# Moments, powers and scatters at other steps, results added on VectorE ahead of the attention, and maxima reduced over two banks and one bank in turn

**Profile.** How to read it: one execution, slowest core, us unless ns; L and a number is a source line. 1 busy time by engine, 2 the same in 40 slices (tenths; PEclk the granted TensorE clock), 3 DMA queues, 4 the chain that set the end, 5 groups by cost and what they waited for, 6 DMA issues and landing times.

```text
span 1047.7 us, 13956 instructions
## 1 busy us (share of the span) xinstructions
PE 756.4 (72%) x4418; PEld 439.2 (42%) x4418; DVE 563.5 (54%) x1150; ACT 519.4 (50%) x877; POOL 468.9 (45%) x612
## 2 busy tenths in 40 slices
PE   3313398988862688888887888788888638988870
PEld 2212156878751233333332332233323315887760
DVE  6223233434322778887876787578871613343334
ACT  4221222544431378787877866586776301444430
POOL 8747300556564133434344427744542630465660
PEclk9999999999995589998988989798988869999995
DMA  7301200222205000000000001100110121222218
GB/s 235 104 32 59 76 23 23 71 83 79 83 25 161 0 2 12 18 7 18 6 18 3 16 7 51 41 7 15 35 34 21 43 70 30 74 81 80 75 49 240
DMA packets 69519, 55.13 MB, mean 53 GB/s; under 512 B 12828, under 2 KB 62751, under 8 KB 69446
## 3 DMA queue, kind: packets, MB, share of 16 engines
q1 hardware_dynamic: 60358, 36.38, 12.4%
q0 software_dynamic: 9088, 17.86, 4.7%
HBM read 29.14 MB, written 24.53 MB: 51 GB/s over the span
## 4 chain that ended last, share of the span: by engine, by line
PE 49%; DVE 12%; issue 11%; POOL 9%; ACT 8%; another core or an unknown queue 8%; DMA 1%; SPq 1%; DVEq 0%; POOLq 0%; ACTq 0%
PE psum L691 7%; PE psum L626 7%; PE psum L597 7%; PE psum L602 6%; DVE neg_max L1135 6%; PE psum L651 5%; ACT probs L809 4%; PE psum L662 3%; PE psum L573 3%; PE psum L583 3%; PE psum L570 2%; POOL slot_rows L1216 2%; PE psum L488 2%; ACT zrow L734 2%
## 5 line engine op out<-in xcount | busy, mean ns | idle before, releaser
L1135 DVE TENSOR_REDUCE neg_max<-psum 128x1 f32<-128x512 f32 x512 | 334.0, 685 | 101.9 <-PE psum L662 84.7
L809 ACT ACTIVATE probs<-psum 128x1024 f32<-128x1024 f32 x256 | 255.5, 1027 | 89.0 <-PE psum L651 76.5
L662 PE MATMUL psum<-k_stack,q_parts 32*128 32x512 f32 x512 | 141.1, 545 | 43.2 <-DVE neg_max L1135 40.8
L1223 POOL DMA_INDIRECT result_rows<-yrow,zslot x80 | 79.5, 994 | 160.5 <-ACT yrow L785 137.9
L691 PE MATMUL psum<-probs,v_pad 128*32 128x512 f32 x1024 | 149.8, 659 | 0.2
L651 PE MATMUL psum<-q_full,k_stack 32*128 32x512 f32 x512 | 130.1, 517 | 27.2 <-ACT probs L809 19.6
L1091 DVE TENSOR_TENSOR work<-work,psum 128x512 f32<-128x512 f32 x110 | 74.4, 687 | 135.4 <-PE psum L583 49.7
L1216 POOL DMA_INDIRECT slot_rows<-zrow,slot x128 | 124.2, 971 | 50.1 <-issue 36.5
L651 PEld LDWEIGHTS psum<-q_full,k_stack 32*128 32x128 f32 x512 | 50.6, 197 | 171.8 <-ACT probs L809 98.3
L770 ACT ACTIVATE work<-psum 128x512 f32<-128x512 f32 x110 | 65.6, 598 | 92.6 <-PE psum L570 51.6
L1294 POOL TENSOR_TENSOR q_parts<-q_first,q_round 128x512 fp32r<-128x512 f32 x32 | 40.8, 1274 | 148.9 <-ACT q_first L817 148.8
(11 more groups left out here) (185 smaller groups left out, 960.3 us busy)
## 6 DMA issues: line engine op xcount, KB each, us to landing
zrow<-result_rows SPq DMA_DIRECT2D x32, 256.0 KB, 4.8
zslot<-slot_rows SPq DMA_DIRECT2D x40, 144.0 KB
probs<-slot_rows SPq DMA_DIRECT2D x38, 144.0 KB
slot_rows<-padrow SPq DMA_DIRECT2D x17, 144.0 KB, 2.6
x<-in_x SPq DMA_DIRECT2D x8, 256.0 KB, 3.9
slot_rows<-zrow,slot POOLq DMA_INDIRECT x128
acc<-acc SPq DMA_DIRECT2D x64, 32.0 KB
acc<-recip SPq DMA_DIRECT2D x32, 64.0 KB
```

The lines of the kernel that those rows point to most:

```text
L662: mm(bank(M_BANK[m % 3]), q_parts[rows, u % 2, qt * P:(qt + 1) * P], k_stack[rows, u % HI, :], start=True, stop=True).then_inc(m_filled, 1)
L809: nc.scalar.activation(probs[:, k % PRING, 2 * jp:2 * jp + 2, :], psum[:, b:b + 2, :], ACT.Exp, scale=float(DH) ** -0.5).then_inc(s_freed, 1)
L1135: reduce(neg_max[:, u % 2, qt, j:j + 1], bank(M_BANK[m % 3]), AX.X, ALU.max, negate=True).then_inc(m_freed, 1)
L1223: nc.gpsimd.indirect_dma_start(d["yd"], bass.IndirectOffsetOnAxis(ap=slots_of(n)[:, b, ROW_ID:ROW_ID + 1].bitcast(U32), axis=0), yrow[:, n ...
```

**Timings so far.**

- median of the timed runs: 1059.26 us
- profiled execution, and its span: 1049.61 us, 1047.7 us
- busy in the span: PE, DVE, ACT, POOL: 756.4, 563.5, 519.4, 468.9 us
- first maximum and last exponential of the attention, about: 335.7 and 797 us
- reduction of a maximum, DVE, 128x512 from PSUM, x512: 685 ns each in the mean
- exponential, ACT, 128x1024 from PSUM, x256: 1027 ns each
- reduction of 128x96 to 128x12 in SBUF, DVE: 0.23 us
- addition of one set of results: DVE, POOL (128x512): 0.69 us, 1.27 us
- power of 12 columns, POOL: 2.28 us
- an indirect store of the scatter, POOL: about 0.97 us, and 0.3 us between two

**Computes.**

```python
def attention(queries, keys, values):                 # 16 heads of width 8
    q, k, v = (relu(a @ W.T + b) for a, W, b in ...)
    score = einsum('bhsd,bhtd->bhst', qh, kh) / sqrt(8)
    a = einsum('bhst,bhtd->bhsd', softmax(score), vh)
    return transpose(a, (0, 1, 3, 2)).reshape(q.shape) + queries

def ffn(x):                                           # 8 experts, the best 2 of each token
    probs = softmax(layernorm_affine(x) @ gate_w.T)
    w = normalised top-2 weights of probs
    out = swiglu(x, shared)
    for e in range(8):
        out = out + w[:, e] * swiglu(x, expert[e])
    return out

x = queries                                           # (16, 256, 128)
x = x + 0.5 * ffn(layernorm(x))
x = x + attention(layernorm(x))
x = x + 0.5 * ffn(layernorm(x))
```

**Change tried.** Four things. The maxima are reduced five times per unit over two neighbouring banks at once and six times over one (11 instructions instead of 16), in the banks 5, 6, 7, with the waits of TensorE worked out per tile; the order of the two S events and of the four M of a step is turned. All additions of the first feed-forward's results (CB) move from POOL, one group inside each of six groups of the attention, to VectorE ahead of the first maximum. The powers are cut into BR and BR2 and, with the scatters, go to chosen steps of a unit (`quiet`), at most one per step; the scatters and the last BR that no longer fit go behind the attention. The moments of the second routing stand five steps instead of two behind POST.

```diff
-        S_BANK, ACC_BANK, M_BANK = (0, 2), 4, (6, 7, 5)
+        S_BANK, ACC_BANK, M_BANK = (0, 2), 4, (5, 6, 7)
...
-        AT = {"LN": 2, "RECIP": 3, "Z": 3, "YT": 5, "POST": 7, "CB": 11}
+        AT = {"LN": 2, "RECIP": 3, "Z": 3, "YT": 5, "POST": 7}
...
-        M_ORDER = (2, 3, 0, 1)
+        S_FIRST, S_LAST = 1, 0
...
+        def quiet(k):
+            return k + {0: 1, 1: 0, 2: 0, 3: 2}[k % KB]
+
+        late = []
         for n in range(PER_PHASE, len(BATCHES) - 1):
             groups = BATCHES[n][1]
             for g in groups:
-                k = fill(behind_m, 4 * (posted[g] + 2), moments(1, [g])) // 4
-            k = fill(behind_m, 4 * k, variance_of(n)) // 4 + 1
-            at_end[k].append(("BR", n))
+                k = fill(behind_m, 4 * (posted[g] + 5), moments(1, [g])) // 4
+            k = quiet(fill(behind_m, 4 * k, variance_of(n)) // 4 + 1)
             if n == len(BATCHES) - 2:
                 break
+            at_end[k].append(("BR", n))
+            at_end[quiet(k + 1)].append(("BR2", n))
...
-            for m, ev in enumerate(scatters(n)):
-                at_end[k + 1 + m].append(ev)
+            for ev in scatters(n):
+                k = quiet(k + 1)
+                (at_end[k] if k < NK else late).append(ev)
...
-            out = [("S", k, 0)] + halves[0] + ([behind_s[2 * k]] if behind_s[2 * k] else [])
+            out = [("S", k, S_FIRST)] + halves[0] + ([behind_s[2 * k]] if behind_s[2 * k] else [])
...
-            if r == AT["CB"] and g + 2 < NG:
-                out += [("CB", g + 2)]
...
-        attention = [("CB", 0)] + [("MOM", 0, t) for t in range(GT)] + [("LN", 0), ("CB", 1), ("Z", 0), ("YT", 0), ("PROJ", 0), ("PROJ", 1)]
+        attention = [("CB", 0)] + [("MOM", 0, t) for t in range(GT)] + [("LN", 0), ("Z", 0), ("YT", 0), ("PROJ", 0), ("PROJ", 1)]
+        attention += [("CB", g) for g in range(1, NG)]
...
-        second = spread_z(m) + turns(m, False) + ...
+        second = late + [("BR", m), ("BR2", m)] + spread_z(m) + turns(m, False) + ...
...
+        def bank_of(m):
+            u, p = divmod(m, 16)
+            if p == 15:
+                return M_BANK[2 * (u % 2)]
+            return M_BANK[(p + u % 2) % 3]
+
+        def reductions(m):
+            u, p = divmod(m, 16)
+            return 11 * u + (11 if p == 15 else 2 * (p // 3) + (1 if p % 3 < 2 else 2))
+
+        freed_by, held, asked = {}, {}, 0
+        for m in range(16 * NU):
+            needed = reductions(held[bank_of(m)]) if bank_of(m) in held else 0
+            freed_by[m], asked = (needed if needed > asked else 0), max(asked, needed)
+            held[bank_of(m)] = m
...
-                        if m >= 2 and m % 2 == 0:
-                            pe.wait_ge(m_freed, m - 1)
+                        if freed_by[m]:
+                            pe.wait_ge(m_freed, freed_by[m])
...
-                        reduce(neg_max[:, u % 2, qt, j:j + 1], bank(M_BANK[m % 3]), AX.X, ALU.max, negate=True).then_inc(m_freed, 1)
+                        p = m % 16
+                        if p == 15 or p % 3:
+                            tiles = 2 if p < 15 and p % 3 == 1 else 1
+                            b = bank_of(m - tiles + 1)
+                            at = p - tiles + 1
+                            dve.wait_ge(m_filled, m + 1)
+                            if at == 0 and u >= 2:
+                                dve.wait_ge(max_lo, u - 1)
+                            reduce(neg_max[:, u % 2].rearrange("p t j -> p (t j)")[:, at:at + tiles], psum[:, b:b + tiles, :], AX.X, ALU.max,
+                                   negate=True).then_inc(m_freed, 1)
...
-                    elif kind == "CB" and ev[1] < 2:
+                    elif kind == "CB":
                         combine(0, ev[1])
```

More of the change, by code:

```diff
@@ L252, in build @@
         for n in range(PER_PHASE):
-            first += moments(0, BATCHES[n][1]) + variance_of(n) + [("BR", n)] + (spread_z(0) + [("GATES",)] if n == 0 else [])
+            first += moments(0, BATCHES[n][1]) + variance_of(n) + [("BR", n), ("BR2", n)] + (spread_z(0) + [("GATES",)] if n == 0 else [])
         first += [("IDS",)]
@@ L260, in build @@
         AV_LAG, M_LEAD = 2, 6
-        AT = {"LN": 2, "RECIP": 3, "Z": 3, "YT": 5, "POST": 7, "CB": 11}
+        AT = {"LN": 2, "RECIP": 3, "Z": 3, "YT": 5, "POST": 7}
         PER_GROUP = HI * KB
         NU, NK = HI * NG, HI * KB * NG
-        M_ORDER = (2, 3, 0, 1)
+        S_FIRST, S_LAST = 1, 0
         def maxima(n):
-            return [("M", n // GT, n % GT, j) for j in M_ORDER] if n < NU * GT else []
+            return [("M", n // GT, n % GT, j) for j in range(HJ)] if n < NU * GT else []
         behind_m = [None] * (4 * NK)
@@ L303, in build @@
                 at_end[k + 1] += [("BD", 1, g), ("LG", n, g)]
-            k = fill(behind_m, 4 * (k + 2), route_of(n, R0)) // 4
+            k = fill(behind_m, 4 * (k + 3), route_of(n, R0)) // 4 + 1
             at_end[k] += [("EX", n), ("POS", n)]
             k = fill(behind_m, 4 * (k + 2), route_of(n, R1)) // 4
-            for m, ev in enumerate(scatters(n)):
-                at_end[k + 1 + m].append(ev)
+            for ev in scatters(n):
+                k = quiet(k + 1)
+                (at_end[k] if k < NK else late).append(ev)
         assert not left_over
@@ L325, in step_events @@
                 out += [("EVAC", k // (2 * KB) - 1)]
-            out += [("S", k, 1)] + halves[1] + ([behind_s[2 * k + 1]] if behind_s[2 * k + 1] else [])
+            out += [("S", k, S_LAST)] + halves[1] + ([behind_s[2 * k + 1]] if behind_s[2 * k + 1] else [])
             if kb == KB - 2 and u + 1 < NU:
@@ L347, in build @@
         m, n = len(BATCHES) - 2, len(BATCHES) - 1
-        second = spread_z(m) + turns(m, False) + [("RECIP", NG - 1)] + route_of(m, R0) + [("EX", m)] + [("BD", 1, g) for g in BATCHES[m][1]]
+        second = late + [("BR", m), ("BR2", m)] + spread_z(m) + turns(m, False) + [("RECIP", NG - 1)] + route_of(m, R0) + [("EX", m)] + [("BD", 1, g) for g in BATCHES[m][1]]
         second += [("GU", 0), ("GU", 1), ("POS", m)] + route_of(m, R1) + [("POST", NG - 1), ("PR", 0)]
-        second += moments(1, BATCHES[n][1]) + variance_of(n) + [("BR", n), ("PR", 1)] + scatters(m) + shared(2, 4) + spread_z(n) + turns(n)
+        second += moments(1, BATCHES[n][1]) + variance_of(n) + [("BR", n), ("BR2", n), ("PR", 1)] + scatters(m) + shared(2, 4) + spread_z(n) + turns(n)
         second += route_of(n, R0) + [("EX", n), ("POS", n), ("CNT", 1)] + route_of(n, R1) + scatters(n) + [("TAB", 1)]
@@ L563, in gate_up @@
                     else:
-                        pe.wait_ge(m_freed, len(max_of))
-                        pe.wait_ge(s_freed, use_of["S", NK - 1, 1] + 1)
+                        pe.wait_ge(m_freed, reductions(len(max_of) - 1))
+                        pe.wait_ge(s_freed, use_of["S", NK - 1, S_LAST] + 1)
                 if i == 0:
@@ L645, in run @@
                         u, kb = divmod(k, KB)
-                        if kb == 0 and jp == 0:
+                        if kb == 0 and jp == S_FIRST:
                             pe.wait_ge(s_freed, use_of["MT", u] + 1)
@@ L658, in run @@
                             pe.wait_ge(q_ready, u + 1)
-                        if m >= 2 and m % 2 == 0:
-                            pe.wait_ge(m_freed, m - 1)
+                        if freed_by[m]:
+                            pe.wait_ge(m_freed, freed_by[m])
                         rows = slice(32 * j, 32 * j + 32)
-                        mm(bank(M_BANK[m % 3]), q_parts[rows, u % 2, qt * P:(qt + 1) * P], k_stack[rows, u % HI, :],
+                        mm(bank(bank_of(m)), q_parts[rows, u % 2, qt * P:(qt + 1) * P], k_stack[rows, u % HI, :],
                            start=True, stop=True).then_inc(m_filled, 1)
@@ L686, in run @@
                         i = u % HI
-                        pe.wait_ge(s_freed, use_of["S", k, 1] + 1)
+                        pe.wait_ge(s_freed, use_of["S", k, S_LAST] + 1)
                         if kb == 0 and i % 2 == 0 and k > 0:
@@ L806, in run @@
                         _, k, jp = ev
-                        if k >= PRING and jp == 0:
+                        if k >= PRING and jp == S_FIRST:
                             act.wait_ge(av_done, k - PRING + 1)
@@ L824, in run @@
                         if u >= 2:
-                            act.wait_ge(s_freed, use_of["S", KB * (u - 2) + KB - 1, 1] + 1)
+                            act.wait_ge(s_freed, use_of["S", KB * (u - 2) + KB - 1, S_LAST] + 1)
                         nc.scalar.copy(q_full[:, u % 2, :], bank(b)).then_inc(s_freed, 1)
@@ L1131, in run @@
                         m = max_of[ev]
-                        dve.wait_ge(m_filled, m + 1)
-                        if m % 16 == 0 and u >= 2:
-                            dve.wait_ge(max_lo, u - 1)
-                        reduce(neg_max[:, u % 2, qt, j:j + 1], bank(M_BANK[m % 3]), AX.X, ALU.max, negate=True).then_inc(m_freed, 1)
```

(13 more changed lines are left out.)

**Effect.** Run time went up by 2.0%.

The changed kernel took 1082.96 us, the median of 10 runs (1081.05 to 1088.19), against 1061.31 us for the kernel before (10 runs, 1056.49 to 1074.21). The ratio is 1.0201, 95% interval 1.0164 to 1.0238: about 21 us slower. The profiled execution took 1082.35 us with a span of 1080.5 us. The profiled execution of the kernel before (1049.61 us) lies some 12 us under its median, so the two traces stand further apart (32.8 us) than the medians do.

What follows compares the result with a forecast made beforehand. No engine was held full in the attention; TensorE, VectorE and ScalarE were coupled, with TensorE waiting in order for maxima or score banks. Terms: 9 + 9 + 4 + 1 - 5 = 18 us off, 1041 us, range 1022 to 1058 us.

Steps and rivals of the forecast that it cites:

- Half of what VectorE saves reaches the end.: In the attention: of some 18 us VectorE saves on paired reductions, 9 us shorten the kernel, as ScalarE and TensorE bind as much.
- cheaper reductions: Maxima in the attention: 0.11 to 0.12 us of fixed cost saved per pair, 160 pairs, 9 us off the end.
- The way to slower that the prediction named: Attention pairs: VectorE waits 0.2 us more for both banks, 160 times, adding 32 us, near 1070 us; slower had chance 0.10.
- The POOL terms: POOL burst about 6 and 3 us off, spread scatters and moments about 4 off; about 3 and 2 us back.
- The stretch of 500 to 550 us: Attention: an undisturbed 50 us gets 32 exponentials done, the next one, with POOL's additions and two powers, 25.
- The costs in front: Ahead of the first maximum: POOL's small operation takes 0.66 us beside VectorE's additions, 0.2 alone; about 3 us back.
- the forecast gain of 1 us: In front of the first maximum: cheaper pairs save about 1 us.
- The tail: Behind the attention: the last power, moved there, costs ScalarE about 2 us.

**Why the prediction was wrong.**

**The main cause.** The two-bank reduction makes VectorE start late. It cannot begin before the second bank is filled, and between the two fills TensorE's in-order program puts, in two of the five pairs of a unit, score matmuls and in one of them a multiplication with the values (1.06 us) as well. With every maximum reduced alone and all else as changed, the kernel took 1031.9 us, 2.1% less than before; with only this late start added to the singles it took 1071.5 us. Holding the first bank until the second is reduced too, with singles and without the late start, made it 1046.5 us. The pairs cost 0.041 of the time before, about 43 us; the late start alone costs 0.040, the late release alone 0.013 (each ratio taken on the chip of its own run). The sum of the two is 0.011 above what the pairs cost; that lies within the noise, and what the longer instruction saves was not measured by itself.

**"Half of what VectorE saves reaches the end."** This step failed, and it failed in its sign. The forecast put 9 us off for cheaper reductions; the pairs cost 43 us. The saving was there, smaller than estimated: a pair is busy for 1.223 us against 1.29 us for two singles in a row, 0.07 us instead of 0.11 to 0.12, and the reductions' busy time fell by 13.8 us. The forecast's own figures give less than it took from them: 1024 elements at 1.1 ns and one fixed cost of 0.12 us are 1.25 us, only 0.04 us under the 1.29 us of two singles. But VectorE was not full (42 us in 50 before the change), so less busy time did not shorten the attention. What counted was when a bank is read and given back, and there the pair is worse: it waited 0.49 us for TensorE where a reduction before the change waited 0.08 us. The Trainium skill, page Perfetto Trace Analysis, section Optimizing Scalar/DVE Operations, says both halves of this: grouping can help an engine that is saturated, and where Scalar or Vector are not saturated but cause bubbles on other engines, breaking instructions up may let work finish sooner. This case's runs agree with the second half, 1031.9 us with singles and 1083.0 us with pairs; no run here shows the first half.

**The way to slower that the prediction named** was this one: VectorE waiting for both banks while TensorE cannot refill the first, at 0.2 us for each of 160 pairs, ending near 1070 us. It got a chance of 0.10 although the waiting could be seen coming: three banks hold one pair and one tile, and the events list shows which pairs have values and scores between their two tiles. A pair waited 0.49 us, two reductions before together 0.16, so 0.33 us more instead of the assumed 0.2. What TensorE had between the two tiles is part of it only: in the first unit, where it had nothing there, 16 maxima took 11.4 us with pairs and 9.7 us one by one.

**The POOL terms were right in the direction of their sum, and too small on both sides.** Additions, powers, scatters and moments were put at 13 us off and 5 us back, a net of 8. With that part alone, and the maxima reduced as before, the kernel took 1035.7 us, 1.7% or about 18 us less (0.9754 to 0.9898). ScalarE copies the accumulator once in 8 steps; from the first of these copies to the twelfth the traces differ by 29.7 us (309.1 before, 279.4 with the POOL part alone), and over the last four stretches of 8 steps 17.5 us came back (99.0 before, 116.5 with the part alone). Part of the work only moved: POOL's busiest of these stretches, with 25.4 us, was the eleventh before, and the thirteenth, with 25.9 us, after. The stretch with the burst of powers went from 34.1 to 24.0 us, and its granted clock from 0.80 to 1.00. Two stretches in which POOL had added results went from 26.3 and 27.5 us to 23.9. That is not the price of an addition by itself, as a stretch with the same addition took 23.7 us before: what differed was TensorE's granted clock, 1.00 in that one and 0.94 and 0.88 in the two. Whether the additions had a part in that fall stays open. The stretch of 500 to 550 us, which the forecast called undisturbed, was not: it had an addition at 501.43 us and a granted clock of 0.93.

```profile
389.58:413.25 23.67, 20.35 (x146) 7.38 (x146) 20.89 (x37) 19.57 (x23) 5.96 (x8) 1.00 0.03 8
437.21:463.55 26.34, 21.84 (x146) 7.88 (x146) 21.91 (x41) 19.59 (x24) 6.84 (x10) 0.94 0.03 7
487.47:514.96 27.49, 23.18 (x146) 8.67 (x146) 21.90 (x41) 19.74 (x24) 6.84 (x10) 0.88 0.03 6
```

These are those three stretches before the change, the one of 23.7 us first: stretch, length, busy time and count of PE, PEld (TensorE's weight loads), DVE, ACT and POOL, granted clock, DMA share, GB/s.

**The costs in front were sized well.** From the first addition to the first maximum the time grew from 17.8 to 21.1 us, 3.3 us against a forecast of 3: four small POOL operations took 4.08 us beside VectorE's additions instead of 1.75 us. The Trainium skill, page SBUF — State Buffer, section Who interferes with whom, says that a VectorE instruction with two inputs in SBUF contends with a GpSimd instruction that reads SBUF; these two durations agree. The first unit's maxima, with nothing else running, took 11.4 us instead of 12.3, the forecast gain of 1 us, but not for the reason given: reduced one by one in the new order, with TensorE waiting for each bank by itself, they took 9.7 us. The waits brought the gain and the pairs gave most of it away; that the number came out was luck.

**The tail was missed.** The forecast gave 2 us for what moves behind the attention; that stage took 250.4 us against 250.0. The cost came ahead of it. With the POOL part alone changed the last 8 steps took 25.2 us instead of 15.5, with 8.6 us in which ScalarE waits for nothing that the profile names, while POOL issues the late scatters. With the maxima part alone changed, and so the scatters back at their old places, the last 8 steps took 18.8 us, against 28.4 with both. So the POOL part costs some 10 us there. Which piece of it does, and what holds ScalarE, stays open: with singles in the new order only one such stop of 3.8 us stands in the trace, and the last 8 steps took 25.2 us all the same.

**Part of the loss came with a lower TensorE clock.** The eight steps of the changed kernel that began at 420.44 us ran at a granted clock of 1.00 of full speed (2.4 GHz) throughout and took 26.0 us, against 24.0 us before at the same clock; the eight after them had 0.82 granted, so part of them at the 1.2 GHz level, and took 28.6 us. Ahead of that fall TensorE had been busy for 23.95 of 26.03 us; before the change it was busy for 20.96 of 23.96 us in such a stretch and kept its clock, and with the late release alone it was busy for 22.62 of 24.35 us and kept it too. What set off the fall stays open. With singles the same eight steps stayed at 1.00 and took 23.8 us.

```profile
420.44:446.47 26.03, 23.95 (x151) 9.04 (x151) 20.55 (x24) 20.57 (x25) 13.42 (x26) 1.00 0.06 18
446.47:475.05 28.58, 26.63 (x147) 9.61 (x147) 21.01 (x31) 19.88 (x24) 3.65 (x7) 0.82 0.03 6
...
433.79:457.56 23.77, 21.37 (x147) 7.93 (x147) 21.23 (x41) 19.57 (x23) 4.35 (x8) 1.00 0.03 8
```

These are two windows of the changed kernel and, last, the one of the kernel with singles that answers the second; the columns are those of the windows above.

The second to the eighth stretch of 8 steps show how much this is. With pairs the seven took 193.2 us, with singles 166.7 us. Three of the seven ran at 1.00 with pairs and were 2.2 us longer each; the other four had 0.81 or 0.82 granted and were 4.8 to 5.3 us longer. If the waits cost 2.2 us in each, as an estimate from the three, they make 15 us of the 26.5, and the lower clock goes with the other 11. The last two stretches lost 11 us more; there the clock granted was 0.73 and 0.58 with pairs, 1.00 and 0.75 with singles. No run holds the clock fixed, so the split stays an estimate.

**What does not add up.** The POOL part alone gives -1.7%, the maxima part alone +2.5%, both +2.0%, so the pairs with their order and waits cost 2.5% on the kernel before and 3.7% on the one with the POOL part. The two differ by 1.3 points, with an interval of about 1.1, so barely more than the noise. Before, some steps waited for POOL anyway, and a late maximum may have hidden behind that; this was only argued.

**What to carry to other kernels.**

Before merging two reductions, ask whether the engine that runs them is the full one. Here it was not, and 0.07 us saved per pair stood against about 0.3 us more waiting. Between two engines that hand banks to each other, ask instead when the first operand is ready and when the buffer comes free. Producing the inputs of a merged instruction back to back is not enough by itself: with nothing between the two tiles and three banks, the first unit's maxima still took 11.4 us with pairs and 9.7 us one by one. Whether pairs pay with more banks was not tried. And a forecast of what a burst costs should look at the granted clock of the stretch that it takes as its measure: two stretches that seemed to pay 2 to 4 us for an addition had a lower granted clock.

**What was not expected of the hardware.**

In the changed kernel, gathering TensorE's two waits for two neighbouring maxima into one took 35 us off its busy time on the maxima (177.4 to 142.9 us) and made the kernel 1.9 points slower. Two of these matmuls, on different rows of the array, are busy for 0.49 us when they run side by side (at 526.25 us of the changed kernel's trace) and for 0.99 us when a wait for a bank stands between them (at 524.33 us); that count said nothing about the time. ScalarE's unexplained stops of 2.4 to 5.2 us beside a row of scatters were there in the kernel with the POOL part alone (three) and in the changed one (two); with singles in the new order there was one, of 3.8 us. What ends them stays open.
